# The last stage of a routed-expert kernel: sixteen contexts loaded and stored one by one, or in pairs

## The edit

The 16 contexts become nine steps, `TAIL`: seven pairs (0 and 1, 2 and 3, up to 12 and 13) and then contexts 14 and 15 alone. A pair is loaded by one transfer of 512 KB, in which a partition's piece is 4 KB (the two contexts lie behind each other in `ydram`); it is added by two additions of 512 columns; and it is stored by one transfer of 256 KB, whose pieces are still 1 KB each, since two contexts lie 128 KB apart in the result. Contexts 14 and 15 are handled as before. There are nine semaphores `d_yl`, and the counts of `s_f1`, `s_f2` and `d_o` go by steps.

```diff
+TAIL = tuple((c, 2) for c in range(0, C - 2, 2)) + ((C - 2, 1), (C - 1, 1))
-        def landing(c):
+        def landing(c, w):
-            return flat[:, n * 2 * CL * P:(n + 1) * 2 * CL * P].rearrange("p (t k e) -> p t k e", k=2, e=P)
+            return flat[:, n * 2 * CL * P:(n + w) * 2 * CL * P].rearrange("p (t k e) -> p t k e", k=2, e=P)
-        d_yl = [sem(f"d_yl{c}") for c in range(NC)]
+        d_yl = [sem(f"d_yl{i}") for i in range(len(TAIL))]
-            for c in range(NC):
-                sp.dma_start(landing(c), y_v[:, c * CL:(c + 1) * CL, :, :]).then_inc(d_yl[c], 16)
-            sp.wait_ge(d_o, 16 * NC)
+            for i, (c, w) in enumerate(TAIL):
+                sp.dma_start(landing(c, w), y_v[:, c * CL:(c + w) * CL, :, :]).then_inc(d_yl[i], 16)
+            sp.wait_ge(d_o, 16 * len(TAIL))
-            for c in range(NC):
-                o = X[:, c * CL:(c + 1) * CL, :]
-                dve.wait_ge(d_yl[c], 16)
-                dve.tensor_tensor(o, landing(c)[:, :, 0, :], o, ALU.add).then_inc(s_f1, 1)
-                dve.wait_ge(s_f1, c + 1)
-                dve.tensor_tensor(o, o, landing(c)[:, :, 1, :], ALU.add).then_inc(s_f2, 1)
+            for i, (c, w) in enumerate(TAIL):
+                o = X[:, c * CL:(c + w) * CL, :]
+                dve.wait_ge(d_yl[i], 16)
+                dve.tensor_tensor(o, landing(c, w)[:, :, 0, :], o, ALU.add).then_inc(s_f1, 1)
+                dve.wait_ge(s_f1, i + 1)
+                dve.tensor_tensor(o, o, landing(c, w)[:, :, 1, :], ALU.add).then_inc(s_f2, 1)
-            for c in range(NC):
-                act.wait_ge(s_f2, c + 1)
-                act.dma_start(out_v[:, c, :], X[:, c * CL:(c + 1) * CL, :].rearrange("p b e -> p (b e)")).then_inc(d_o, 16)
+            for i, (c, w) in enumerate(TAIL):
+                act.wait_ge(s_f2, i + 1)
+                act.dma_start(out_v[:, c:c + w, :],
+                              X[:, c * CL:(c + w) * CL, :].rearrange("p (c b) e -> p c (b e)", b=CL)).then_inc(d_o, 16)
```

## The computation

```python
x = L0_attn_x                                   # (16, 256, 128)
xn = _layernorm(x, axis=-1)
x = x + attn(xn) + ffn(xn)
# attn: probs[..., None] * vsum[:, None]        (softmax over the contexts)
# ffn:  y + z, where
cw = (one_hot(top_idx) * weights[..., None]).sum(axis=1)     # two of 16 experts for each token
y = einsum('teh,ehd,te->td', a, w2, cw) + cw @ b2            # routed experts
z = silu(xf @ sw1 + sb1) * (xf @ sw3 + sb3) @ sw2 + sb2      # shared expert
```

## Where the time went without the edit

| | us |
|---|---|
| median of 3 executions | 261.24 |
| lowest, highest | 260.04, 261.77 |
| the profiled execution, its own time | 261.67 |
| its span, first to last instruction | 259.8 |
| the tail in it, from the first load's issue (239.5) to the end | 20.3 |

### Profiler output for the unedited kernel

How to read it: one execution, slowest core, us unless ns; L and a number is a source line. 1 busy time by engine, 2 the same in 40 slices (tenths; PEclk the granted TensorE clock), 3 DMA queues, 4 the chain that set the end, 5 groups by cost and what they waited for, 6 DMA issues and landing times.

```text
span 259.8 us, 5535 instructions
## 1 busy us (share of the span) xinstructions
PE 216.3 (83%) x1284; PEld 170.1 (65%) x1285; DVE 185.7 (71%) x525; ACT 115.0 (44%) x331; POOL 151.3 (58%) x170
## 2 busy tenths in 40 slices
PE   0669996799999999999599999999999999990000
PEld 0459943279676655652189999899999999980000
DVE  4898998768765797825747777677777777760495
ACT  2233532831216332224346767676676767750000
POOL 8134058777777777771017777777776777774000
PEclk9999997999999999999979999999999999997555
DMA  5999501446111111110322434343333333311998
GB/s 178 348 383 338 121 29 61 146 141 225 64 58 57 59 57 57 57 59 23 80 57 87 109 112 113 96 116 114 101 110 96 115 109 107 96 51 42 288 395 288
DMA packets 29463, 33.37 MB, mean 128 GB/s; under 512 B 5683, under 2 KB 24627, under 8 KB 29091
## 3 DMA queue, kind: packets, MB, share of 16 engines
q1 hardware_dynamic: 22566, 21.17, 27.9%
q0 software_dynamic: 4576, 9.91, 10.3%
q10 hardware_dynamic: 2304, 2.10, 2.3%
HBM read 18.84 MB, written 14.32 MB: 128 GB/s over the span
## 4 chain that ended last, share of the span: by engine, by line
PE 76%; DVE 8%; DMA 6%; ACT 3%; SPq 3%; issue 2%; POOL 1%; POOLq 0%; ACTq 0%
PE PS L997 15%; PE PS L1016 14%; PE PS L899 8%; PE PS L867 6%; PE PS L868 6%; PE PS L878 4%; PE PS L837 4%; PE PS L1006 4%; PE PS L991 4%; DMA xnT<-ydram 4%; PE PS L1007 3%; SPq L344 3%; PE PS L855 3%; PE PS L830 2%; DVE st L432 2%
## 5 line engine op out<-in xcount | busy, mean ns | idle before, releaser
L419 POOL DMA_INDIRECT ydram<-fw x79 | 75.7, 958 | 44.4 <-DVE fw L703 27.4
L411 POOL DMA_INDIRECT xslot<-XR,idx x64 | 63.5, 993 | 29.5 <-issue 18.0
L1016 PE MATMUL PS<-fw 89*128 (+1 forms) x316 | 49.3, 278 | 0.1
L1016 PEld LDWEIGHTS PS<-fw 89*128 89x128 f32 (+1 forms) x316 | 41.8, 192 | 0.8 <-issue 0.3
L695 DVE TENSOR_TENSOR prod<-prod,PS 128x176 f32<-128x176 f32 x79 | 26.7, 338 | 21.3 <-ACT prod L805 20.8
L805 ACT ACTIVATE prod<-PS 128x176 f32<-128x176 f32 x79 | 25.1, 317 | 18.5 <-PE PS L997 17.9
L997 PE MATMUL PS<-w13h,rxh 128*128 x79 | 32.6, 413 | 0.7 <-DVE rxl L690 0.7
L810 ACT ACTIVATE fw<-PS 88x256 f32<-88x256 f32 x79 | 30.1, 380 | 1.4 <-PE PS L1007 1.0
L703 DVE TENSOR_SCALAR fw<-PS,fw 128x128 f32<-128x128 f32 x79 | 27.7, 350 | 2.8 <-PE PS L1016 2.4
L800 ACT ACTIVATE rxh<-PS 128x128 fp32r<-128x128 f32 x79 | 21.9, 278 | 16.5 <-PE PS L991 16.5
L766 ACT ACTIVATE sS<-PS,sbc 128x512 f32<-128x512 f32 (+1 forms) x18 | 12.2, 686 | 37.5 <-PE PS L868 31.9
(11 more groups left out here) (135 smaller groups left out, 347.0 us busy)
## 6 DMA issues: line engine op xcount, KB each, us to landing
fw<-xslot SPq DMA_DIRECT2D x79, 72.0 KB
fw<-in_w SPq DMA_DIRECT2D x1, 2816.0 KB, 16.0
X<-in_x SPq DMA_DIRECT2D x4, 512.0 KB, 6.2
XR<-ydram SPq DMA_DIRECT2D x8, 256.0 KB, 5.4
out<-X ACTq DMA_DIRECT2D x16, 128.0 KB, 5.3
xnT<-ydram SPq DMA_DIRECT2D x8, 256.0 KB, 7.9
fw<-in_w SPq DMA_DIRECT2D x1, 1536.0 KB, 18.7
ydram<-fw POOLq DMA_INDIRECT x79, 2.2
```

The source lines that it names most:

```text
L411: pool.indirect_dma_start(xslot, bass.IndirectOffsetOnAxis(ap=idx[:, k, t:t + 1], axis=0), XR[:, t, :], None).then_inc(d_sc[k][h], 16)
L419: pool.indirect_dma_start(ydram, bass.IndirectOffsetOnAxis(ap=RX[:, v, TOK:TOK + 1].bitcast(I32), axis=0), yb[:, v, :], None).then_inc(d_y ...
L1016: ins = pe.matmul(PS[:, 6 + b, 0:P], raT[0:n, b, k * P:(k + 1) * P], w2[0:n, bass.ds(e * 2 * P + k * P, P)], start=(k == 0), stop=(k == 1))
```

## Measured

New time over old: 0.9944, so faster.

The changed kernel takes 259.36 us (median of 16 executions), the kernel before 261.16 (of 16): a ratio of 0.9944, 95% interval 0.9921 to 0.9967, or 0.9 to 2.1 us less. 259.7 had been forecast, in a range from 258.5 to 261.4.

A forecast was written before the change was run, and what follows sets the result against it. The DMA engines bound the tail: dry at 257.0 in place of 258.1, plus 0.5 us for the late engine and 0.2 for landing, last landing 257.7, 1.6 us earlier; forecast 259.7 us, range 258.5 to 261.4.

The forecast's parts named there:

- The sum: Tail, work per DMA engine: dry at 257.0 against 258.1, last landing at 257.7, 1.6 us before 259.3.
- Pieces of 4 KB: Tail loads beside stores: 160 ns per piece, 10 less than two of 2 KB, 0.6 us per engine.
- Loads alone: Tail's first stretch, before stores move: a 4 KB piece takes 186 ns, the middle of 160 and 211.
- Fewer issues ... nothing: SP's and ACT's issues in the tail: nine in place of sixteen, beside transfers, gain nothing.
- The hole: DMA engines before the last store: their idle gap closes, as the last store joins a queue still full.
- the three signs of being wrong: Tail: 4 KB pieces at 170 ns or more beside stores; engines idle during first pair's landing; late engine holding last context.
- The first store: Tail's first store: issued at about 244.2, packets begin 1.2 us later at 245.4; other end 247.8.
- Bytes, not pieces: Rival on tail transfers: the path carries fixed bytes, engines dry at 258.1 as before; time 261.1; chance 0.24.
- More than forecast: Rival on tail loads: first stretch's surplus and the late engine vanish, landing 2.65 us earlier; time 258.6; chance 0.12.
- Slower: Rival on tail loads: 4 KB pieces cost 291 ns, at 73 ns per KB; time 265.9; chance 0.04.

The follow-up runs named there:

- e2_stores: Changed kernel's paired additions and stores, but sixteen loads of one context in 2 KB pieces; ratio to the kernel before 1.0011.
- after_again: The changed kernel run once more, unaltered, for a second trace of its tail; tail 18.9 us.
- e10_alone: Changed kernel, but SP issues three pair loads and holds the other six until the first store has landed; ratio to the kernel before 1.0019.
- e1_loads: Changed kernel's pair loads, but additions and stores by single contexts as in the kernel before; ratio to the kernel before 0.9949.
- e8_2kb_single: Kernel before with nine loads, pairing contexts that aren't neighbours (2 KB pieces); additions and stores single; ratio to the kernel before 0.9973.
- e7_halves: Changed kernel, but each pair loaded by two transfers of 64 partitions each, 4 KB pieces, sixteen loads; ratio to the kernel before 1.0162.
- e9_tiles: Kernel before with 32 loads of one tile (128 KB, 1 KB pieces) in place of 16; ratio to the kernel before 1.0064.

## Review

### Why the prediction was right

*The sum.* 1.6 us were forecast; the medians differ by 1.8, the ratio gives 1.5 and the tails 1.1 to 1.4. The bound was read rightly: the work of DVE and ACT could be changed without effect (e2_stores), and the DMA engines' time set the end. The last store packet ended 18.2 us after the first load's issue, where the forecast has 257.7 - 239.5 = 18.2. That it agrees so closely is luck: two steps of the sum were off, in opposite directions (below).

*Pieces of 4 KB.* 160 ns beside stores: measured 182 in the changed kernel's mixed stretch and again in that of after_again (247.4 to 249.4), but 160 in e10_alone's (250 to 254: 339 pieces in 84.9% of 64 engine-us). By the prediction's own sign of being wrong, 170 ns or more beside stores, this step failed as a mean. As the price of a piece that doesn't wait it was right (half took 159 or less); why some wait in the changed kernel's mix, and none in e10_alone's, stays open. By tails, nine loads in 2 KB pieces stand at 19.2 and 19.4 us and in 4 KB pieces at 18.9 (after, after_again, e1_loads): 0.3 to 0.5 us, beside the 0.6 of the sum. The times would allow more.

*Loads alone.* I took 186 ns from a range of 160 to 211, with no cause. Measured were 166, near the better end. Most of it comes from the number and size of the loads: 105 ns per 2 KB with sixteen, 89 with nine. By tails, sixteen loads (20.0, 20.3) against nine with the same pieces (19.2, 19.4) are 0.6 to 1.1 us; by times it is 0.3 to 0.7, not clear of zero. Nor is the surplus tied to SP's issuing, near whose end I had seen it stop: in the changed kernel it is nearly absent while SP still issues. So the step "Fewer issues ... nothing" was wrong: it priced what an issue costs the engine that issues it, and not what many small transfers cost those that carry them. That the surplus would go by bytes, one end of my range, is ruled out.

*The hole.* Right: the last context's additions end before the queue of stores is empty, and the store queue now runs full to its end. It closes with nine loads whatever their pieces: e8_2kb_single's share from 254 to 256 is 1.09, and it is empty at 256.6, without a second rise. So of the three signs of being wrong the other two did not come: no late engine holds the last context back, and the engines had a share of 0.80 while the first pair landed.

*The first store.* Wrong: the packets were to begin 1.2 us after the issue since SP's unissued loads held the store back; the lag stayed at 3.7 us, and e10_alone shows that loads issued around it hold it back. In the tail's own time they begin at 8.8 us (249.0 - 240.2), even later than the late end of the range (247.8 - 239.5 = 8.3). This step was off by the whole amount and cost little, as the sum had it: loads fill the engines meanwhile. Two errors of the sum, a load stretch that is faster than taken (166 ns for 186) and a mix that begins later and is dearer (182 for 160), nearly cancel.

*The rivals.* "Bytes, not pieces" falls with 403 GB/s where there had been 293. "More than forecast" had its condition nearly met, 166 ns where 160 is no surplus, and not its time, 258.6, since the stores began late and the mix was dear. "Slower" rested on the dear 16 KB pieces of a load to 96 partitions; e7_halves found nearly that price per KB again, 286 ns for 4 KB, in a load to 64 partitions. So such loads are dear here, and the point against the rival, that the pair loads go to 128, held.

### What to carry to other kernels

Where DMA engines set the end of a stage, take the price per piece and the rate of each queue in a stretch of its own, and compare it with the same pieces in another stretch: a surplus that one stretch has and another has not may be work to be won, whatever the issuing engine shows. A mean can hide that most pieces cost the usual and a few wait. Here it paid to merge transfers over more bytes of each partition, and not to spread them over fewer partitions. A pair of changes that always go together (fewer transfers, larger pieces) can be pulled apart by pairing things that aren't neighbours; how much each is worth takes more executions than were run here. Before a run that splits transfers, ask how fast the issuing engine can issue them: in e9_tiles that was the limit, and neither theory could be read from it.

### What the runs showed of the hardware

A load to half of the partitions ran at 237 GB/s, one to all of them at 403, with the same pieces. In the stretch of loads alone, after its start, transfers of 256 and 512 KB ran at 303 (306 in a second trace) and 380 GB/s with 2 KB pieces, and at 403 with 4 KB; 128 KB transfers ran at 251, where SP's issues allowed at most 276. Beside stores the 256 KB transfers show no such loss (85 ns for a 2 KB piece against 105). In e9_tiles SP issued one load every 0.475 us, one behind the other. A store issued among loads of 256 KB and more to 128 partitions waited 3.5 to 4.1 us for its first packet, 2.9 when most of the loads were issued behind it, 1.3 among loads of 128 KB, and 0.9 with no load near.
